# A DLRM tower with CIN layers: one table field gathered in all tiles, and the last z products of tiles 5 and 6 placed in their own tile

## The edit

The warm field is gathered in every tile. Its one-hots, its table on chip, their loads, the products and the copies of the results are taken out, so GpSimd issues one gather more in each of tiles 5, 6 and 7. In TensorE's program, tiles 5 and 6 end with the z products that need the hosted sums, and with z1, of the tile itself; in tiles 6 and 7 these no longer stand after the first sums. Lines that only declare, size or wait for the warm buffers are cut from the diff below.

```diff
-WARM_FROM = (5,)
-WARM = range(M0, M0 + len(WARM_FROM))
-WARM_CHUNKS = 10
-WARM_BANK = 5
-
-
 def hot_n(i):
 
-    return (TILES - (HOT_FROM + WARM_FROM)[i]) * R
-
-
-HOT_AT = [Q * sum(hot_n(j) for j in range(i)) for i in (*HOT, *WARM)]
-
-
-def warm_at(t):
-
-    return sum(t0 <= t for t0 in WARM_FROM)
+    return (TILES - HOT_FROM[i]) * R
+
+
+HOT_AT = [Q * sum(hot_n(j) for j in range(i)) for i in HOT]
 
 
 def late_fields(t, n):
 
     if n == 0:
         return range(HOT_EARLY if t == HOT0 else M0, M0)
-    return range(GROUPS[n].start + (warm_at(t) if n == 1 else 0), GROUPS[n].stop)
+    return GROUPS[n]
...
+LATE_ROWS = TILES - 3
...
-            def load_warm_ids(i):
-
-                sp.wait_ge(hot_ready, (5 + 1) * HOT_PARTS)
-                n = Q * hot_n(i)
-                sp.dma_start(warm_slots[i - M0][:, 0:n],
-                             hot_ids[:, HOT_AT[i]:HOT_AT[i] + n].broadcast_to([P, n])).then_inc(warm_ids_loaded[i - M0], 16)
-
-            def load_warm_tables():
-                sp.dma_start(warm_row_sb[:, :], warm_row).then_inc(warm_row_loaded, 16)
-
-                sp.wait_ge(turn_made, TURNS)
-                for i in WARM:
-                    size = tables[i].shape[0] // WARM_CHUNKS
-                    sp.dma_start(warm_tables[0:size, i - M0, :, :],
-                                 tables[i].rearrange("(p c) k -> p c k", c=WARM_CHUNKS)).then_inc(warm_tables_loaded, 16)
...
-            load_warm_tables()
-            load_warm_ids(WARM[0])
...
-            def make_warm(i):
-                dve.wait_ge(warm_ids_loaded[i - M0], 16)
-                if i == WARM[0]:
-                    dve.wait_ge(warm_row_loaded, 16)
-
-                    dve.wait_ge(hot_made, (U_HOT + 1) * HOT_PARTS)
-                else:
-                    dve.wait_ge(warm_made, i - M0)
-                size = tables[i].shape[0] // WARM_CHUNKS
-                for c in range(WARM_CHUNKS):
-                    last = dve.tensor_scalar(warm_one_hot(i, c), warm_slots[i - M0][0:size, 0:Q * hot_n(i)],
-                                             warm_row_sb[0:size, c:c + 1], None, ALU.is_equal)
-                last.then_inc(warm_ready, 1)
...
-                n = HOT_EARLY if first else SS + warm_at(t)
-                if warm_at(t):
-                    dve.wait_ge(warm_kept, warm_at(t))
+                n = HOT_EARLY if first else SS
...
-            def warm(i):
-                pe.wait_ge(warm_tables_loaded, 16 * len(WARM))
-                pe.wait_ge(warm_ready, i - M0 + 1)
-                size = tables[i].shape[0] // WARM_CHUNKS
-                for c in range(WARM_CHUNKS):
-                    for q in range(Q):
-                        last = pe.matmul(warm_ps(i)[q * K:(q + 1) * K, :], warm_tables[0:size, i - M0, c, :],
-                                         warm_one_hot(i, c, range(q, q + 1)),
-                                         start=(c == 0), stop=(c == WARM_CHUNKS - 1))
-                last.then_inc(warm_made, 1)
-
             def tile(g, t, first=False):
                 if first:
 
                     pe.wait_ge(hot_kept, 3)
                 for k in range(P2_FILLS):
-                    if FILL_BANKS[k] == WARM_BANK and HOT0 < t <= HOT0 + len(WARM):
-                        pe.wait_ge(warm_kept, t - HOT0)
                     if FILL_BANKS[k] == HOT_BANKS[5] and t == HOT0:
                         pe.wait_ge(hot_kept, len(HOT_GROUPS))
                     sums_fill(g, t, k)
 
-                if not first:
+                if not first and t <= LATE_ROWS:
                     z2_last(g, t - 1)
                     z1(g, t - 1, z_ps[:, 0, :]).then_inc(z_made, 1)
                 sums_fill(g, t, P2_FILLS)
@@ -1033,13 +956,18 @@
                 if first:
                     pe.wait_ge(hot_kept, 5)
                 z2_packed(g, t)
-
-                hidden2(g, t - 1)
-                z2_first(g, t)
+                if LATE_ROWS <= t < TILES - 1:
+                    z2_first(g, t)
+                    hidden2(g, t - 1)
+
+                    z2_last(g, t)
+                    z1(g, t, z_ps[:, 0, :]).then_inc(z_made, 1)
+                else:
+
+                    hidden2(g, t - 1)
+                    z2_first(g, t)
                 if first:
                     hot(5)
-                if HOT0 <= t < HOT0 + len(WARM):
-                    warm(WARM[t - HOT0])
...
-            def keep_warm(i):
-                act.wait_ge(warm_made, i - M0 + 1)
-                act.activation(hot_feats[:, i, HOT_N - hot_n(i):], warm_ps(i), ACT.Copy).then_inc(warm_kept, 1)
...
-    hot_ids = np.concatenate([by_q[i, :, (HOT_FROM + WARM_FROM)[i]:].reshape(1, -1) for i in (*HOT, *WARM)], axis=1)
+    hot_ids = np.concatenate([by_q[i, :, HOT_FROM[i]:].reshape(1, -1) for i in HOT], axis=1)
```

More of the change, by code:

```diff
@@ L175, in weights_of, with dlrm_tower @@
     return B0 + unit - U_P2B, W_P2, ROWS[1]
-def dlrm_tower(nc, ids, hot_ids, table_row, warm_row, tables, dense_t, w1, w2_t, vectors, wt1, wt2, out):
+def dlrm_tower(nc, ids, hot_ids, table_row, tables, dense_t, w1, w2_t, vectors, wt1, wt2, out):
     with ExitStack() as ctx:
@@ L195, in dlrm_tower @@
         row_sb = sb("row_sb", [P, HOT_CHUNKS])
-        warm_row_sb = sb("warm_row_sb", [P, WARM_CHUNKS])
         hot_tables = sb("hot_tables", [P, len(HOT), HOT_CHUNKS, K])
@@ L255, in dlrm_tower @@
         HOT_FEATS0 = HOT_CHUNKS * HOT_W[4]
-        KEPT = len(HOT) + len(WARM)
+        KEPT = len(HOT)
         hot_feats = u_flat[:, HOT_FEATS0:HOT_FEATS0 + KEPT * HOT_N].rearrange("p (i n) -> p i n", i=KEPT)
[L259 to L266, removed]
         h2_all = own_flat[:, 0:TOP2 // P * BATCH].rearrange("p (m b) -> p m b", m=TOP2 // P)
@@ L273, in dlrm_tower @@
         slot_a, slot_b = sb("hot_idx", [P, HOT_W[2]], I32)[:, :], dense_sb[:, 0:HOT_W[4]].bitcast(I32)
-        SLOT_C0 = WARM_TABLES0 + len(WARM) * WARM_CHUNKS * K
+        SLOT_C0 = HOT_FEATS0 + KEPT * HOT_N
         slot_c = u_flat[:, SLOT_C0:SLOT_C0 + HOT_W[6]].bitcast(I32)
@@ L279, in dlrm_tower @@
         slot_after = (None, None, None, 2, None, 3, None, 4)
-        warm_slots = (slot_a,)
         banks = ctx.enter_context(nc.psum_tensor("banks", [P, 8, BANK], F32))
@@ L313, in hot_bank @@
             return banks[:, HOT_BANKS[n], 0:len(fields) * hot_n(fields[0])].rearrange("p (i n) -> p i n", i=len(fields))
-        def warm_ps(i):
-            at = sum(hot_n(j) for j in WARM if j < i)
-            return banks[:, WARM_BANK, at:at + hot_n(i)]
         Z1_BANK, H1_BANKS, H2_BANKS = 0, (2, 3, 4, 5), (7, 1)
@@ L341, in dlrm_tower @@
         hot_tables_loaded = [sem(f"hot_tables_loaded{n}") for n in range(len(HOT_GROUPS))]
-        warm_row_loaded, warm_tables_loaded = sem("warm_row_loaded"), sem("warm_tables_loaded")
-        warm_ids_loaded = [sem(f"warm_ids_loaded{i}") for i in WARM]
-        warm_ready, warm_made, warm_kept = sem("warm_ready"), sem("warm_made"), sem("warm_kept")
         hot_ready, hot_made, hot_kept = sem("hot_ready"), sem("hot_made"), sem("hot_kept")
@@ L861, in _ @@
                 late_tile(0, t, first=(t == HOT0))
-                if t - HOT0 < len(WARM):
-                    make_warm(WARM[t - HOT0])
                 add_dense(0, t - 1)
@@ L1209, in tile @@
                 keep_h2(g, t - 1)
-                if HOT0 <= t < HOT0 + len(WARM):
-                    keep_warm(WARM[t - HOT0])
             act.wait_ge(zeroed, 1)
@@ L1267 @@
     by_q = ids.reshape(TILES, Q, R, FIELDS).transpose(3, 1, 0, 2)
-    hot_ids = np.concatenate([by_q[i, :, (HOT_FROM + WARM_FROM)[i]:].reshape(1, -1) for i in (*HOT, *WARM)], axis=1)
+    hot_ids = np.concatenate([by_q[i, :, HOT_FROM[i]:].reshape(1, -1) for i in HOT], axis=1)
     table_row = np.arange(P * HOT_CHUNKS, dtype=np.float32).reshape(P, HOT_CHUNKS)
-    warm_row = np.arange(P * WARM_CHUNKS, dtype=np.float32).reshape(P, WARM_CHUNKS)
-    arrays = {"ids": ids, "hot_ids": hot_ids, "table_row": table_row, "warm_row": warm_row}
+    arrays = {"ids": ids, "hot_ids": hot_ids, "table_row": table_row}
     for f in range(FIELDS):
```

## The computation

```python
e = jnp.stack([tbl_0[ids[:, 0]], tbl_1[ids[:, 1]], ..., tbl_25[ids[:, 25]]], axis=1)   # (1024, 26, 32)
x1 = jnp.einsum('bik,bjk,hij->bhk', e, e, W1) + b1[None, :, None]
x2 = jnp.einsum('bik,bjk,hij->bhk', x1, e, W2) + b2[None, :, None]
z = jnp.sum(jnp.concatenate([x1, x2], axis=1), axis=-1)
h = jnp.concatenate([z, dense_ctx], axis=1)
h = jnp.maximum(h @ W_top1 + b_top1, 0.0)
h = jnp.maximum(h @ W_top2 + b_top2, 0.0)
y = h @ W_top3
```

## The kernel as it stood

| what | value |
|---|---|
| time, median of 3 runs | 242.25 us (241.25 to 243.17) |
| profiled execution, its own time | 243.41 us |
| its span | 241.6 us |
| TensorE matmul busy | 223.0 us (92%) |
| VectorE busy | 158.3 us (66%) |
| ScalarE busy | 126.1 us (52%) |
| GpSimd busy | 154.1 us (64%) |
| chain that ended last | PE 63%, POOL 21%, issue 7%, DMA 5% |

### One profiled run, no edit

One profiled execution on the slowest core, in us unless ns is written; L12 is line 12 of the kernel. 1 busy time (PEld: TensorE's weight loads), 2 busy tenths in 40 slices (PEclk: granted clock), 3 DMA queues, 4 the chain that ended last, 5 costly groups with the idle time before them and its releaser, 6 DMA issues.

```text
span 241.6 us, 9269 instructions
## 1 busy us (share of the span) xinstructions
PE 223.0 (92%) x4107; PEld 199.5 (83%) x4107; DVE 158.3 (66%) x438; ACT 126.1 (52%) x236; POOL 154.1 (64%) x162
## 2 busy tenths in 40 slices
PE   0699989877897999999999999999999999999995
PEld 0266548777697788999999999999999999999994
DVE  6979699999938999993792099059319707911001
ACT  0277765458655503662674376258439626735221
POOL 5777777787777777777777777777777774000000
PEclk9999999999999999999999999999999999999999
DMA  6960463223460341312130213213122221210200
GB/s 129 341 211 15 107 201 90 70 53 61 96 174 16 69 115 25 74 20 58 21 81 14 64 26 69 54 24 78 32 47 46 46 61 18 62 38 15 61 4 1
DMA packets 15043, 16.80 MB, mean 70 GB/s; under 512 B 4977, under 2 KB 12866, under 8 KB 15003
## 3 DMA queue, kind: packets, MB, share of 16 engines
q1 hardware_dynamic: 10043, 13.66, 20.8%
q0 software_dynamic: 4960, 2.55, 7.2%
HBM read 10.51 MB, written 0.00 MB: 44 GB/s over the span
## 4 chain that ended last, share of the span: by engine, by line
PE 63%; POOL 21%; issue 7%; DMA 5%; ACT 2%; DVE 0%; SPq 0%; POOLq 0%
POOL rows L525 21%; PE banks L927 19%; PE banks L918 13%; PE banks L910 12%; PE banks L966 4%; PE banks L992 4%; PE banks L958 3%; PE banks L959 3%; DMA sums<-sums 2%; DMA rows<-in_tbl,idx 2%; PE banks L948 1%; ACT sums L1165 1%; PE banks L1105 1%; PE banks L1003 1%; DMA idx<-in_ids 1%
## 5 line engine op out<-in xcount | busy, mean ns | idle before, releaser
L525 POOL DMA_INDIRECT rows<-in_tbl,idx x155 | 152.5, 984 | 48.0 <-issue 46.3
L1165 ACT ACTIVATE sums<-banks 75x504 f32<-75x504 f32 (+2 forms) x72 | 49.8, 702 | 39.5 <-PE banks L918 24.8
L927 PE MATMUL banks<-sums,wr_mem 115*128 115x128 f32 (+3 forms) x496 | 60.4, 278 | 0.2
L927 PEld LDWEIGHTS banks<-sums,wr_mem 115*128 115x128 f32 (+3 forms) x496 | 57.2, 192 | 1.3 <-issue 0.3
L1137 ACT ACTIVATE blocks<-feats 32x640 f32<-32x640 f32 (+1 forms) x64 | 36.3, 568 | 12.8 <-DVE banks L626 12.0
L743 DVE TENSOR_TENSOR h_sb<-banks,h_dense 128x512 f32<-128x512 f32 x7 | 4.8, 689 | 52.8 <-PE banks L959 52.8
L910 PE MATMUL banks<-blocks,pairs 128*75 128x72 f32 x512 | 36.1, 230 | 2.5 <-ACT blocks L1137 2.5
L918 PE MATMUL banks<-blocks,pairs 64*59 64x54 f32 (+1 forms) x2048 | 36.8, 219 | 1.7 <-issue 1.2
L910 PEld LDWEIGHTS banks<-blocks,pairs 128*75 128x75 f32 x512 | 35.4, 148 | 3.5 <-issue 2.0
L918 PEld LDWEIGHTS banks<-blocks,pairs 64*59 64x59 f32 (+1 forms) x2048 | 33.6, 132 | 5.0 <-issue 2.5
L643 DVE TENSOR_TENSOR pairs<-banks,feats 128x512 f32<-128x512 f32 (+3 forms) x32 | 33.8, 1056 | 0.0
(11 more groups left out here) (81 smaller groups left out, 219.5 us busy)
## 6 DMA issues: line engine op xcount, KB each, us to landing
rows<-in_tbl,idx POOLq DMA_INDIRECT x155, 4.1
sums<-sums SPq DMA_DIRECT2D x8, 216.0 KB
hot_tables<-in_tbl SPq DMA_DIRECT2D x8, 125.0 KB
sums<-sums SPq DMA_DIRECT2D x8, 120.0 KB
wr_mem<-in_w_t SPq DMA_DIRECT2D x1, 896.0 KB, 8.3
wr_mem<-in_w_t SPq DMA_DIRECT2D x1, 768.0 KB, 6.2
hot_idx<-in_hot_ids SPq DMA_DIRECT2D x2, 384.0 KB, 5.6
sums<-sums SPq DMA_DIRECT2D x8, 90.0 KB
```

The source lines that it names most:

```text
L525: pool.indirect_dma_start(rows[t % 2][:, f * K:(f + 1) * K], None, tables[f], bass.IndirectOffsetOnAxis(ap=idx[t % 2][:, f:f + 1], axis=0) ...
L927: last = pe.matmul(z_ps[:, 1, :], wr[0:n, unit, :], sums[0:n, unit, :], start=(start and unit == units[0]), stop=(unit == Z2_LAST[-1]))
L1165: act.activation(sums[0:ROWS[c], UNIT0[c]:UNIT0[c] + COLS[c], :].rearrange("w c (h n) -> w h c n", h=HALVES)[:, :, :, r0 * QH:(r0 + n) * Q ...
```

## Forecast, written ahead of the run

The prediction took TensorE to set the end from tile 2 on: 3.3 us of new waits less 1.8 us of removed products gives +1.5, less some overlap about +1.2, so 243.4 us, range 241.0 to 245.6.

## On the chip

Slower: a run takes 1.7% more time than it did.

| kernel | median | lowest to highest | ratio to the kernel before (95% interval) |
|---|---|---|---|
| before | 242.2 us | 241.25 to 243.17 | |
| changed | 248.56 us | 245.8 to 250.08 | 1.0173 (1.0111 to 1.0235) |

In two of the four executions of the changed kernel, the profiled one (250.08 us) among them, TensorE's granted clock fell for some microseconds; the ratio leaves these two out and puts the changed kernel at about 242.2 x 1.0173 = 246.4 us. The forecast was 243.4 us with a range to 245.6.

What follows compares the result with a forecast made beforehand.

Steps and rivals of the forecast that it cites:

- Two waits for the hosted sums, 3.3 us: Ends of tiles 5 and 6: TensorE must wait for the hosted sums, 1.75 and 1.55 us, 3.3 in all.
- The z work costs in its new place what it frees in the old: Tiles 5 to 7: last z part and z1 add 3.2 us in tile 5; tile 6 swaps its z; tile 7 lacks 3.2.
- some overlap: End of the kernel: the sum of +1.5 us shrinks by some overlap to about +1.2 us.
- The removed products give 1.8 us: Between tiles 2 and 3: dropping the 80 one-hot products takes 1.79 us of TensorE off the chain.
- this risk: Tile 5: a late gather could add up to 1.5 us more, as no z work there covers it.
- The gathers of tiles 6 and 7 are covered: Tile 7's blocks would be ready by about 212.5 us, before TensorE starts that tile near 213.7, so its gathers are covered.
- The end behind tile 7's start only loses z: From tile 7's start to the end: TensorE lacks the 3.2 us of z.

## Review

### Why the prediction was wrong

The forecast was +1.2 us: 1.8 us of removed one-hot products given back, 3.3 us of new waits for the hosted sums paid, the extra gathers covered. The measured change is about +4.2 us (ratio 1.0173, 1.0111 to 1.0235).

**Main cause: the z products of tiles 5 and 6, moved to the end of their own tile.** Made alone, with the one-hot products kept and no extra gather, this move took the kernel to 246.65 us, ratio 1.0176 (1.013 to 1.0222), as much as the whole change; with only tile 6's z moved the ratio was 1.0056 (1.0022 to 1.0089). With the change made but its three extra gathers left out, the ratio was still 1.0132 (1.009 to 1.0174). In their old place, between the first and second sums of the next tile, the z products found their operands already moved, and ScalarE drained the first sums behind them. At the end of its own tile TensorE has run out of other work before the DMAs have moved the sums: with the move alone it stood idle for 1.36 and 1.08 us there.

Step by step:

- *Two waits for the hosted sums, 3.3 us.* Right in size: with the move alone, the stretches from a tile's first z products to its last grew by 1.87 + 1.59 = 3.5 us, waits included.
- *The z work costs in its new place what it frees in the old (3.2 us added, 3.2 dropped), and some overlap even takes 0.3 off.* This term was mis-sized, and it is the largest of the steps that failed. z takes 3.45 us where it now stands and frees only 3.10 and 3.04 us where it stood, because the second sums then wait for drains; the second sums themselves ran another 0.7 us longer. With the waits, the move alone cost 4.9 us in the trace, and about 4.3 by the times, not 3.3.
- *The removed products give 1.8 us, as TensorE sets the end from tile 2 on.* Right as a length: with the gathers added and every z product left in its old place, tile 2 to tile 5 took 62.31 us in place of 64.09. It failed as a gain in the changed kernel's profiled execution, where GpSimd held the chain up to tile 5: TensorE reached tile 5 early and then stood idle for 1.87 us before its blocks, so the same stretch took 64.05 us. GpSimd works through its gathers at its own pace (0.94 us and 0.30 between them), and no time saved on TensorE brought them sooner. In that execution one early gather took 3.78 us; with the z products left in their old place, which makes no difference to the program up to tile 5, the longest took 1.99, the gathers ran 1.7 us earlier, and tile 5 did not wait. So this wait came with a late stream of gathers, and need not come in every execution. The prediction named tile 5 as this risk but left it out of the sum. Leaving tile 5's extra gather out of the changed kernel lowered the ratio to 1.0126 (1.0083 to 1.017), which overlaps with that of the change.
- *The gathers of tiles 6 and 7 are covered.* Right: leaving them out as well gave 1.0132, no less than without tile 5's alone. But this cover costs more than it hides: with every z product in its old place, the gathers made TensorE stand idle for 1.13 and 1.20 us in tiles 6 and 7, and the stretches of these tiles grew by 1.7 us each.
- *The end behind tile 7's start only loses z.* No term stood for anything else there, and 1.0 to 1.2 us came on top. With 160 instructions fewer in TensorE's stream, a transfer of instructions fell into the cross transfer of tile 7's sums, on which the end waits: 3.85 us in place of 2.70. With 160 instructions put in at the start, the packet left that place, the transfer took 2.67 us, and tile 7 to the end took 29.41 us in place of 30.58. The Trainium skill (Runtime: NRT & Kernel Launch, Instruction fetch mechanics) says that a sequencer refills its instructions in blocks of 16 KiB, 256 instructions, through a DMA queue of its own. The trace agrees: 32 packets and 0.52 MB in the queue before. The page holds the cost of a crossing for mostly hidden; here it was not, and the measurement decides.

The pieces, by the times: the move's 4.3 us, less 1.8 for the products, plus 1.0 for the slower transfer at the end of tile 7, come to 3.5 us. The changed kernel with its three extra gathers left out holds these pieces, and in its trace a wait of 1.30 us in tile 5 as well; it measured 3.2 us (ratio 1.0132). The last 1.0 up to the 4.2 of the change would be the extra gathers; since the intervals overlap, that share is not shown. With every z product in its old place, the change cost about the same (ratio 1.0155) by another way, so the two parts don't add: the moved z takes the place of the waits of tiles 6 and 7.

### To carry to other kernels

Work that fills a gap for a late operand needs its own operands there: read when they land, and count the place that it leaves, not only the one it takes. Time saved on one engine ahead of a stream that another engine paces (here the gathers) ends in a wait at the next meeting point, so put the time at which that stream delivers beside each tile's start. A change in an engine's instruction count also moves the transfers of its code; where the end hangs on one DMA, look for an instruction packet inside it.

### What the hardware showed beyond this

After TensorE's 1.87 us wait in tile 5, its granted clock fell. The windows of the changed kernel (stretch | us, PE, PEld, DVE, ACT, POOL busy, PEclk, DMA share, GB/s):

```profile
165.00:167.00 2.00, 0.18 (x2) 0.00 (x0) 1.90 (x8) 1.52 (x4) 1.70 (x2) 1.00 0.43 64
167.00:168.00 1.00, 0.96 (x14) 0.96 (x15) 1.00 (x3) 0.63 (x2) 0.69 (x2) 1.00 0.09 16
168.00:169.00 1.00, 1.00 (x15) 1.00 (x13) 1.00 (x4) 0.59 (x1) 0.70 (x2) 0.75 0.00 0
169.00:170.00 1.00, 1.00 (x10) 1.00 (x10) 1.00 (x3) 0.35 (x1) 0.69 (x2) 0.50 0.13 25
...
172.00:173.00 1.00, 1.00 (x18) 1.00 (x17) 0.00 (x0) 0.34 (x2) 0.69 (x2) 1.00 0.11 15
```

TensorE did next to nothing from 165 to 167, went on at full clock, the 2.4 GHz level, into the stretch from 168 to 169, then stood at 0.50, the 1.2 GHz level, until about 172, although it was busy throughout. The first sums of the tile took 6.13 us in place of 4.48. Waits of 1.30 us (the changed kernel with its three extra gathers left out) and of 1.13 and 1.20 us (the gathers added, every z product in its old place) were followed by no such loss in their traces. Whether the wait brought the fall about was not tried.

A gather that takes 0.94 us in the median took 3.78 us once, at 52.56 us, in the changed kernel's profiled execution. One took 3.73 us with the three extra gathers left out and one 3.75 us with only tile 6's z moved; with the gathers added and every z product in its old place the longest took 1.99. So the length doesn't follow the change. What made it long was not tried.
